# The recurrent layer's projections as one product each, its depthwise convolution moved to ScalarE and VectorE, and the routing of the next half set behind the jobs of this one

## The chip, the cores and the metric

The kernel runs on 1 core of one Trainium2 chip. The metric is the device time of one execution in microseconds (us). PE is TensorE, PEld its weight loads, DVE VectorE, ACT ScalarE, POOL GpSimd, SP SyncE.

## The reference

Four layers are applied to x, a tensor of 4 batches x 512 tokens x 128 channels: x = x + layer(layernorm(x)). They are a causal attention, a mixture of experts, a recurrent layer, and the same mixture of experts again. Cut to what the change touches:

```python
i_raw = causal_depthwise_conv(x @ Wi, conv_i)     # 4 taps for each channel
f_raw = causal_depthwise_conv(x @ Wf, conv_f)     # out += pad(x)[:, k:k+T] * w[:, k]
g_raw = x @ Wg
f = sigmoid(f_raw);  i = silu(i_raw) * (1 - f)
h_t = f_t * h_(t-1) + i_t                         # scan over the tokens
o = h * rsqrt(mean(h*h) + eps) * g_norm_weight * silu(g_raw)
return o @ Wo

# experts: softmax of 8 logits, top 2 of 8 with a bias, tokens sorted by expert
h = silu(xe @ w1[e]) * (xe @ w3[e]);  out = out + h @ w2[e] * m
```

## The kernel before

The program has a long first part (layer norm, attention) and then four rounds of 23 jobs, 92 jobs in all. A job is a tile of up to 128 routed rows of one expert. Round 0 and round 1 are the two halves (2 batches each) of the first expert layer, rounds 2 and 3 those of the second. A job J has a slot s = J mod 23 in its round m = J div 23.

Each engine runs a queue that is written out by hand. In a slot, TensorE does the two up products (`up_tensor`, L1263 and L1266, with moving rows of 352 columns), turns the hidden tile of the job before and the fetched rows of the job after (`turn_tensor_step`, L1229 and L1233), and does the down product of two jobs ago (`down_tensor`, L1279). ScalarE does the silu (L1333), the copy of the turned tiles (L1245) and the copy of the result (`take_out_scalar`, L1340, tile ysb). VectorE multiplies (`mix_vector`, L1394, tile hid). GpSimd stores the result row by row (`return_pool`, L1185) and fetches the rows of later jobs (`gather_pool`, L1177, tile tiled).

Behind this work of a job, each engine has other work of that slot (`between_tensor`, `between_scalar`, `between_vector`, `between_pool`). In rounds 1 and 2 this is, for the two batches b that the round before has finished: add the expert result to x, norm it, turn it (L212), the recurrent layer, norm the sum and turn it again; then the routing of the round to come (logits, softmax, top 2, ranks, slots, spread, lanes, number, ids, experts). The dict IN_LATER says in which slot each stage lies; where it gives two numbers, they are for the two batches. The ids at the end of the routing (tile id_in, L1111) are what `gather_pool` needs for the first rows of the next round; it needs the scaled rows as well, which ScalarE makes (`scale_scalar`, L1019) and SP stores to DRAM (`scaled_sync`, scaled_rows<-xT).

The recurrent layer projects with the convolution folded into the weights: `taps_vector` makes wtap, four weight matrices for each of F and I (column d scaled by tap k), and `project_tensor` adds up four products for each of the two, on shifted rows. The gate G is a fifth kind of product, into F's bank again, after tanh has read it:

```python
for d in range(CONV_K):
    ins = pe.matmul(ps[:, bank, d:T], wtap[:, k, CONV_K - 1 - d, :], xT[:, T * b:T * b + T - d],
                    start=(d == 0), stop=(d == CONV_K - 1))
```

`sigmoids_scalar` reads the banks (tanh L1493, silu L1495, silu of the gate L1497), `recur_vector` makes the scan (L1503, L1505, L1509, L1516), `squares_scalar` squares it (L1523), `finish_tensor` makes the output product and the sums of squares (L1534, L1538), `means_vector` and `rms_pool` the root, `output_vector` adds to x (L1557). `norm_root` on GpSimd makes the roots of the norms (L198).

GpSimd's queue is: return of job J, then the roots of its slot (`between_pool`), then every fetch whose job is due by `fetch_behind`.

## Time and profile before

| what | value |
|---|---|
| median of 3 runs | 636.25 us (635.26 to 636.29) |
| profiled execution, own time | 625.62 us |
| its span, first to last instruction | 623.9 us |
| PE busy | 490.5 us (79%) |
| DVE busy | 340.7 us (55%) |
| ACT busy | 323.0 us (52%) |
| POOL busy | 303.4 us (49%) |
| mean granted TensorE clock | 0.883 |

The profiled execution is 10.6 us shorter than the median of the runs. Times in the rows are from the span's start. Jobs start to be multiplied on VectorE at 261.9 us; from then on the start of instruction L1394 marks each job. A matmul on fp32 data stands as two records.

### The profile page before, as it was taken

What the parts mean: (1) busy time and instruction counts of PE and PEld (TensorE: products, weight loads), DVE (VectorE), ACT (ScalarE), POOL (GpSimd) and SP (SyncE); (2) the same over time, 40 slices, a digit from 0 to 9 for tenths busy, and PEclk for the clock granted to TensorE, in tenths of its full rate; (3) what the DMA queues carried; (4) which work ended last, traced back from release to release, by engine and by line L of the source; (5) the groups of instructions that cost most, each with busy time, mean ns of one, the idle gap of its engine ahead of it and who ended that gap; (6) DMA issues with size and microseconds to landing.
All of it is one profiled execution on the core that took longest, in us unless ns stands there. A gap on an engine that the chain in (4) does not pass through costs nothing. (4 is left out here: it accounts for less than half of the span.)

```text
span 623.9 us, 11448 instructions
## 1 busy us (share of the span) xinstructions
PE 490.5 (79%) x3845; PEld 340.1 (55%) x3861; DVE 340.7 (55%) x798; ACT 323.0 (52%) x620; POOL 303.4 (49%) x320
## 2 busy tenths in 40 slices
PE   2745889688778767888897989886898977689991
PEld 1423466456456445567574745664564566557771
DVE  4756978978977987353651434526243453613221
ACT  1552696658658767546752523455252345635540
POOL 3121465455544266646536671732575273367741
PEclk9895597969769598799997999988698999989996
DMA  5056244244249700201302210212311021232213
GB/s 139 5 125 107 69 86 81 68 87 78 72 93 278 142 11 22 74 22 44 105 26 60 90 43 5 35 25 81 106 47 35 6 36 28 86 114 85 52 39 113
DMA packets 36442, 44.01 MB, mean 71 GB/s; under 512 B 5900, under 2 KB 31012, under 8 KB 36388
## 3 DMA queue, kind: packets, MB, share of 16 engines
q1 hardware_dynamic: 30500, 31.22, 20.5%
q0 software_dynamic: 5888, 12.07, 7.9%
q8 instruction: 34, 0.56, 0.4%
q14 instruction: 20, 0.16, 0.1%
HBM read 26.43 MB, written 15.86 MB: 68 GB/s over the span
## 5 line engine op out<-in xcount | busy, mean ns | idle before, releaser
L1185 POOL DMA_INDIRECT token_out<-ysb,id_out x92 | 92.4, 1004 | 120.9 <-ACT ysb L1340 107.2
L1394 DVE TENSOR_TENSOR hid<-silu,ps 128x352 f32<-128x352 f32 x92 | 47.9, 520 | 157.8 <-PE ps L1266 118.3
L845 POOL TENSOR_TENSOR PP<-PP,E 128x512 f32<-128x512 f32 x64 | 84.2, 1316 | 99.9 <-ACT PP L799 99.8
L762 DVE TENSOR_SCALAR A<-ps 128x1024 int32<-128x1024 int32 x80 | 96.6, 1217 | 21.5 <-PE ps L669 20.9
L799 ACT ACTIVATE PP<-A,feps 128x1024 f32<-128x1024 f32 x80 | 92.0, 1150 | 30.2 <-DVE A L762 30.1
L1177 POOL DMA_INDIRECT tiled<-scaled_rows,id_in x92 | 90.4, 983 | 29.3 <-issue 22.0
L1263 PE MATMUL ps<-room,turned 128*128 x184 | 82.4, 531 | 23.1 <-ACT turned L1245 17.8
L1245 ACT ACTIVATE turned<-ps 128x512 f32<-128x512 f32 (+2 forms) x100 | 56.2, 562 | 58.7 <-PE ps L1233 52.5
L1279 PE MATMUL ps<-room,turned 128*128 x552 | 80.0, 282 | 2.4 <-ACT ysb L1340 2.2
L1333 ACT ACTIVATE silu<-ps 128x352 f32<-128x352 f32 x92 | 42.6, 463 | 72.9 <-PE ps L1263 72.9
L669 PE MATMUL ps<-QS,KS 96*128 96x128 bf16 (+2 forms) x448 | 59.8, 279 | 21.6 <-DVE A L762 14.6
L1266 PE MATMUL ps<-room,turned 128*128 x184 | 74.0, 486 | 0.0
L1279 PEld LDWEIGHTS ps<-room,turned 128*128 128x128 f32 x552 | 71.6, 198 | 3.8 <-issue 3.8
L669 PEld LDWEIGHTS ps<-QS,KS 96*128 96x128 bf16 x448 | 37.8, 112 | 35.4 <-issue 19.0
L1229 PEld LDWEIGHTS ps<-ident,hid 128*128 128x128 f32 x276 | 36.5, 145 | 25.5 <-issue 16.7
L1263 PEld LDWEIGHTS ps<-room,turned 128*128 128x128 f32 x184 | 28.8, 197 | 38.8 <-issue 38.6
L1266 PEld LDWEIGHTS ps<-room,turned 128*128 128x128 f32 x184 | 37.2, 202 | 21.6 <-issue 3.7
L1229 PE MATMUL ps<-ident,hid 128*128 128x128 f32 x276 | 46.8, 280 | 0.1
L808 ACT ACTIVATE E<-ps 128x512 f32<-128x512 f32 x64 | 38.0, 593 | 14.4 <-remote 9.9
L690 PE MATMUL ps<-QS,KS 6*128 6x128 bf16 x256 | 30.1, 249 | 19.4 <-ACT E L808 19.2
L690 PEld LDWEIGHTS ps<-QS,KS 6*128 6x128 bf16 x256 | 17.0, 105 | 34.1 <-ACT E L808 27.6
L1340 ACT ACTIVATE ysb<-ps 128x128 f32<-128x128 f32 x92 | 25.5, 277 | 14.5 <-PE ps L1279 9.4
(196 smaller groups left out, 667.6 us busy)
## 6 DMA issues: line engine op xcount, KB each, us to landing
QS<-parts SPq DMA_DIRECT2D x24, 192.0 KB
KS<-parts SPq DMA_DIRECT2D x24, 192.0 KB
parts<-room SPq DMA_DIRECT2D x32, 128.0 KB, 2.4
scaled_rows<-xT SPq DMA_DIRECT2D x8, 512.0 KB, 2.6
yb<-token_out SPq DMA_DIRECT2D x8, 512.0 KB, 4.3
room<-in_L_ffn_w_dram SPq DMA_DIRECT2D x2, 1408.0 KB, 14.0
tiled<-scaled_rows,id_in POOLq DMA_INDIRECT x92, 2.7
token_out<-ysb,id_out POOLq DMA_INDIRECT x92, 2.3
```

The lines of the kernel that those rows point to most:

```text
L669: return pe.matmul(bank[:, col:col + width], KS[0:96, slot, h, P * j:P * j + P], QS[0:96, slot, h, t0:t0 + width], start=True, stop=True)
L762: v.tensor_scalar(A[:, U % 3, :].bitcast(I32), ps[:, bank:bank + 2, :].rearrange("p k t -> p (k t)").bitcast(I32), 0x7fffffff, None, ALU.b ...
L799: a.activation(PP[:, G % 2, 2 * p:2 * p + 2, :].rearrange("p k t -> p (k t)"), A[:, U % 3, :], ACT.Square, bias=feps[:, G // NG:G // NG + ...
L845: g.tensor_tensor(w, w, E[:, hh % 4, :], MUL).then_inc(s_PD, 1)
L1177: g.indirect_dma_start(rows[:, J % ROWS, :], None, xs_d[m], bass.IndirectOffsetOnAxis(ap=id_in[:, m % 2, s:s + 1], axis=0)).then_inc(s_row ...
L1185: g.indirect_dma_start(yr_d[m], bass.IndirectOffsetOnAxis(ap=id_out[:, m % 2, s:s + 1], axis=0), ysb[:, J % OUTS, :], None).then_inc(s_ret ...
L1229: ins = pe.transpose(ps[:, BK_R, P * c:P * c + P], hid[:, J % 2, P * c:P * c + P], ident[:, :])
L1245: a.activation(turned[:, n % 2, c0:c1, :].rearrange("p c l -> p (c l)"), ps[:, BK_R, P * c0:P * c1], ACT.Copy).then_inc(s_t, 1)
L1263: pe.matmul(ps[:, BK_A, 0:HID], turned[:, n % 2, 3, :], w13[:, bass.ds(e, 1), 0, :].squeeze(1), start=True, stop=True).then_inc(s_AB, 1)
L1266: pe.matmul(ps[:, BK_B + J % 2, 0:HID], turned[:, n % 2, 3, :], w13[:, bass.ds(e, 1), 1, :].squeeze(1), start=True, stop=True).then_inc(s_ ...
L1279: ins = pe.matmul(ps[:, BK_Y, 0:P], turned[0:hw, n % 2, c, :], w2s[0:hw, bass.ds(e, 1), c, :].squeeze(1), start=(c == 0), stop=(c == len(H ...
L1394: v.tensor_tensor(hid[:, J % 2, 0:HID], silu[:, J % 2, :], ps[:, BK_B + J % 2, 0:HID], MUL).then_inc(s_hid, 1)
```

## The change

It has five parts.

1. `project_tensor` makes one product for each of F, I and G, on unscaled weights and unshifted rows: 3 matmuls for a batch where there were 9. G goes to the shared bank BK_X, so it needs no tanh before it. `taps_vector`, wtap and the broadcast of the tap weights go; cw is now [128, 2, 4].
2. The convolution is made from the products: ScalarE copies F and I with the last tap as scale (`taps_scalar`), VectorE adds the three others with one instruction each (`conv_vector`, a product of the PSUM bank with a tap plus the sum so far, 511, 510 and 509 columns). Tanh and silu of I then read SBUF.
3. The slots of rounds 1 and 2 change. The adds of x start in slot 4 instead of 5, the projections lie in slots 8 and 10, the scans in 10 and 13, the output products in 12 and 14, the second turn in 16 and 18. The routing starts in slot 19 instead of 16 and ends in slots 23 and 24, which have no job: they stand behind the last job of the round (LAST_SLOT).
4. GpSimd's roots move to other slots (those of the first norm from slots 4 and 5 to 2 and 3).
5. `fetch_behind` no longer spreads the first fetches of a round over the last jobs of the one before and the first of this: the fetches of slots 0 to 8 all come behind the return of the last job, and from then on one fetch goes behind each return.

```diff
-        cw = sb("cw", [P, 2, C, CONV_K])
-        wtap = sb("wtap", [P, 2, CONV_K, C])
+        cw = sb("cw", [P, 2, CONV_K])
...
-        IN_LATER = {'add x': (5, 6), 'stats x': (6, 7), 'apply x': (7, 8), 'turn x': (8, 9), 'project': (9, 10),
-                    'sigmoids': (9, 10), 'recur': (9, 10), 'squares': (10, 11), 'finish': (10, 11), 'means': (10, 12), 'out': (11, 13),
-                    'stats y': (12, 14), 'apply y': (13, 15), 'turn y': (14, 15),
-                    'logits': 16, 'softmax': 17, 'exp': 17, 'top': 18, 'first': 18, 'second': 19, 'ranks': 19, 'weigh': 20,
-                    'scale': (20, 21), 'slots': 20, 'spread': 21, 'lanes': (21, 22), 'number': 22, 'ids': 22, 'experts': 22}
-        ADDS_IN_LAST = (6, 7)
+
+        IN_LATER = {'add x': (4, 5), 'stats x': (5, 6), 'apply x': (6, 7), 'turn x': (7, 8), 'project': (8, 10), 'taps': (8, 10),
+                    'conv f': (8, 11), 'tanh': (9, 12), 'conv i': (9, 12), 'silu': (10, 13), 'recur': (10, 13), 'squares': (11, 14),
+                    'finish': (12, 14), 'means': (12, 14), 'out': (14, 15),
+                    'stats y': (14, 16), 'apply y': (15, 17), 'turn y': (16, 18),
+                    'logits': 19, 'softmax': 19, 'exp': 19, 'top': 20, 'first': 20, 'second': 21, 'ranks': 21, 'weigh': 21,
+                    'scale': (22, 23), 'slots': 22, 'spread': 23, 'lanes': (23, 24), 'number': 24, 'ids': 24, 'experts': 24}
+        LAST_SLOT = {0: JOBS, 1: 25, 2: 25, 3: JOBS}
+        ADDS_IN_LAST = (4, 5)
...
                 down_tensor(J)
+                for s in range(JOBS, LAST_SLOT[m]):
+                    between_tensor(m, s)
...
             for k, bank in enumerate((BK_F, BK_I)):
                 if b:
-                    pe.wait_ge((s_sg, s_si)[k], b)
+                    pe.wait_ge((s_cf, s_ci)[k], b)
                 if b == 2:
                     pe.wait_ge(s_xr, TB * (k + 1))
-                for d in range(CONV_K):
-                    ins = pe.matmul(ps[:, bank, d:T], wtap[:, k, CONV_K - 1 - d, :], xT[:, T * b:T * b + T - d],
-                                    start=(d == 0), stop=(d == CONV_K - 1))
-                ins.then_inc(s_raw, 1)
-            pe.wait_ge(s_th, b + 1)
-            pe.matmul(ps[:, BK_F, :], win[:, 2, :], xT[:, T * b:T * b + T], start=True, stop=True).then_inc(s_raw, 1)
...
+                pe.matmul(ps[:, bank, :], win[:, k, :], xT[:, T * b:T * b + T], start=True, stop=True).then_inc(s_raw, 1)
+            bank_x_tensor("gate", b)
+            pe.matmul(ps[:, BK_X, :], win[:, 2, :], xT[:, T * b:T * b + T], start=True, stop=True).then_inc(s_raw, 1)
...
+            for k, (bank, to) in enumerate(((BK_F, fg), (BK_I, ui))):
+                a.wait_ge(s_raw, 3 * b + k + 1)
+                a.activation(to[:, b % 2, :], ps[:, bank, :], ACT.Copy, scale=cw[:, k, CONV_K - 1:CONV_K]).then_inc(s_tap, 1)
...
+            for d in range(1, CONV_K):
+                tap = cw[:, k, CONV_K - 1 - d:CONV_K - d]
+                ins = v.scalar_tensor_tensor(to[:, b % 2, d:T], ps[:, bank, 0:T - d], tap, to[:, b % 2, d:T], MUL, ADD)
...
-            return J - ROWS if m == 0 else max(JOBS * m - 3 + s // 2, J - 9)
+            return J - ROWS if m == 0 else max(JOBS * m - 1, J - 9)
```

TensorE's queue, before, in the slot of round 1 with the first projection: the four shifted products of F, those of I (each ends with 509 columns), the gate, then the second turn of x.

```order
L1480 MATMUL ps<-xT,wtap 128x512 [waits s_wtap,s_xT]
L1480 MATMUL ps<-xT,wtap 128x511
L1480 MATMUL ps<-xT,wtap 128x510
L1480 MATMUL ps<-xT,wtap 128x509
L1480 MATMUL ps<-xT,wtap 128x512
L1480 MATMUL ps<-xT,wtap 128x511
L1480 MATMUL ps<-xT,wtap 128x510
L1480 MATMUL ps<-xT,wtap 128x509
L1484 MATMUL ps<-xT,win 128x512 [waits s_th]
L212 MATMUL ps<-ident,xh 128x128 [waits s_norm,s_xT]
```

The same place now:

```order
L212 MATMUL ps<-ident,xh 128x128 [waits s_norm,s_xT]
L212 MATMUL ps<-ident,xh 128x128 x3
L1496 MATMUL ps<-xT,win 128x512 [waits s_wh,s_xT]
L1496 MATMUL ps<-xT,win 128x512
L1498 MATMUL ps<-xT,win 128x512 [waits s_xT]
```

The turn of x stands ahead of the projection now, six of nine products are gone, and the wait for tanh with them.

ScalarE's queue at the end of round 1, before, from the silu of slot 21 to the first turned rows of round 2 (L1019 scales the rows of a half, L1010 makes the high part of the ids; of each, one piece is in slot 21):

```order
L1333 ACTIVATE silu<-ps 128x352 [waits s_hid,s_AB]
L1245 ACTIVATE turned<-ps 128x512 [waits s_yp,s_AB,s_tp]
L1340 ACTIVATE ysb<-ps 128x128 [waits s_ret2,s_yp]
L1019 ACTIVATE xT<-xh,wts 128x128 [waits s_wts]
L1019 ACTIVATE xT<-xh,wts 128x128 x7
L1010 ACTIVATE injobid<-injob,idhi 128x16x23 [waits s_eq]
L1333 ACTIVATE silu<-ps 128x352 [waits s_hid,s_AB]
L1245 ACTIVATE turned<-ps 128x384 [waits s_yp,s_AB,s_tp]
L1340 ACTIVATE ysb<-ps 128x128 [waits s_ret3,s_yp]
L1245 ACTIVATE turned<-ps 128x384 [waits s_yp,s_AB,s_tp]
L1340 ACTIVATE ysb<-ps 128x128 [waits s_ret4,s_yp]
L1340 ACTIVATE ysb<-ps 128x128 [waits s_ret5,s_yp]
```

The same end of the round now, from the silu of the last job:

```order
L1341 ACTIVATE silu<-ps 128x352 [waits s_hid,s_AB]
L1251 ACTIVATE turned<-ps 128x384 [waits s_yp,s_AB,s_tp]
L1348 ACTIVATE ysb<-ps 128x128 [waits s_ret3,s_yp]
L1025 ACTIVATE xT<-xh,wts 128x128 [waits s_wts]
L1025 ACTIVATE xT<-xh,wts 128x128 x7
L1251 ACTIVATE turned<-ps 128x384 [waits s_yp,s_AB,s_tp]
L1348 ACTIVATE ysb<-ps 128x128 [waits s_ret4,s_yp]
L1348 ACTIVATE ysb<-ps 128x128 [waits s_ret5,s_yp]
L1025 ACTIVATE xT<-xh,wts 128x128 [waits s_wts]
L1025 ACTIVATE xT<-xh,wts 128x128 x7
L1016 ACTIVATE injobid<-injob,idhi 128x16x23 [waits s_eq]
L1251 ACTIVATE turned<-ps 128x128 [waits s_tp]
```

The 16 scalings and the high part of the ids have moved behind the last silu, the second eight of them behind the last two result copies.

GpSimd's queue where round 0 ends and round 1 begins, before (L1185 returns, L1177 fetches, L198 a root of the norm):

```order
L1185 DMA token_out<-ysb,id_out 4992x128 x10
L1177 DMA tiled<-scaled_rows,id_in 128x128 x2
L1185 DMA token_out<-ysb,id_out 4992x128
L1177 DMA tiled<-scaled_rows,id_in 128x128 x2
L1185 DMA token_out<-ysb,id_out 4992x128
L1177 DMA tiled<-scaled_rows,id_in 128x128 x2
L1185 DMA token_out<-ysb,id_out 4992x128
L1177 DMA tiled<-scaled_rows,id_in 128x128 x2
```

Now:

```order
L1191 DMA token_out0<-ysb,id_out 4992x128 [waits s_y] x12
L1183 DMA tiled<-scaled_rows1,id_in 128x128 [waits s_tp,s_xs,s_id]
L1183 DMA tiled<-scaled_rows1,id_in 128x128 [waits s_tp] x8
L1191 DMA token_out1<-ysb,id_out 4992x128 [waits s_y]
L1183 DMA tiled<-scaled_rows1,id_in 128x128 [waits s_tp]
L1191 DMA token_out1<-ysb,id_out 4992x128 [waits s_y]
L1183 DMA tiled<-scaled_rows1,id_in 128x128 [waits s_tp]
L1191 DMA token_out1<-ysb,id_out 4992x128 [waits s_y]
L198 TENSOR_TENSOR lnr<-lnv,mhalf 128x4 [waits s_var]
```

The first fetch of the round has moved behind two more returns, nine fetches go in one row, and the pairs of fetches between the first returns are gone.

## Rows read from the trace of the kernel before

**Rows 1.** Windows, VectorE's L1394 alone: start:end, length, busy (x starts), clock.

```profile
554.28:607.40 53.12, 10.43 (x21) 1.00 0.26 67
```

**Rows 2.** Timeline, VectorE: start, length, instruction, [idle before it <- releaser].

```profile
338.01 0.52 DVE L1394 TENSOR_TENSOR hid<-silu,ps 128x352 f32<-128x352 f32 x1 [8.66 <-PE ps L1266]
...
408.82 0.52 DVE L1394 TENSOR_TENSOR hid<-silu,ps 128x352 f32<-128x352 f32 x1 [3.22 <-ACT silu L1333]
...
421.11 0.52 DVE L1394 TENSOR_TENSOR hid<-silu,ps 128x352 f32<-128x352 f32 x1
...
426.12 0.52 DVE L1394 TENSOR_TENSOR hid<-silu,ps 128x352 f32<-128x352 f32 x1 [3.06 <-PE ps L1266]
...
434.80 0.51 DVE L1394 TENSOR_TENSOR hid<-silu,ps 128x352 f32<-128x352 f32 x1
...
444.92 0.52 DVE L1394 TENSOR_TENSOR hid<-silu,ps 128x352 f32<-128x352 f32 x1 [5.51 <-PE ps L1266]
...
549.51 0.52 DVE L1394 TENSOR_TENSOR hid<-silu,ps 128x352 f32<-128x352 f32 x1 [5.58 <-PE ps L1266]
```

**Rows 3.** Timeline, TensorE, round 1: the first projection and what follows it.

```profile
366.87 7.01 PE L1480 MATMUL ps<-xT,wtap 128*128 128x512 f32 x16
...
374.57 0.60 PE L212 MATMUL ps<-ident,xh 128*128 128x128 f32 x4
```

**Rows 4.** Waits: engine, line, releaser: us in total, times, longest.

```profile
PE ps L212 <- DVE xh L205: 12.0, 5, 3.1
```

**Rows 5.** Groups by line: busy us, mean ns, then idle before.

```profile
L1394 DVE TENSOR_TENSOR hid<-silu,ps 128x352 f32<-128x352 f32 x92 | 47.9, 520 | 157.8 <-PE ps L1266 118.3 <-ACT silu L1333 39.3
...
L1509 DVE TENSOR_TENSOR_SCAN rec<-fg,ui 128x512 f32<-128x512 f32 x4 | 4.9, 1224 | 0.1
...
L1516 DVE SCALAR_TENSOR_TENSOR og<-rec,gnh,sg 128x512 f32<-128x512 f32 x4 | 3.0, 752 | 0.1
...
L1493 ACT ACTIVATE th<-ps 128x512 f32<-128x512 f32 x4 | 2.4, 597 | 11.6 <-PE ps L1480 11.6
```

**Rows 6.** Timeline, TensorE, round 1: the output product of a batch, and the next job.

```profile
390.10 1.06 PE L1534 MATMUL ps<-wout,og 128*128 128x128 f32 x8
...
392.06 0.84 PE L1263 MATMUL ps<-room,turned 128*128 x2
```

**Rows 7.** Timeline, round 1, routing on TensorE and ScalarE.

```profile
410.19 1.85 PE L984 MATMUL ps<-gwT,xT 128*128 128x8 f32 x16
...
414.76 1.28 ACT L1007 ACT_TABLE_LOAD   x1
...
427.75 2.43 ACT L1019 ACTIVATE xT<-xh,wts 128x128 f32<-128x128 f32 x8
...
433.40 0.62 ACT L1010 ACTIVATE injobid<-injob,idhi 128x368 bf16<-128x368 bf16 x1
```

**Rows 8.** Timeline, round 1, the end of the routing on VectorE, and the first fetch.

```profile
427.20 0.22 DVE L1072 COPY totE<-ps 128x64 f32<-128x64 f32 x1
...
429.23 0.27 DVE L1081 TENSOR_TENSOR base<-ps,cumE 128x64 f32<-128x64 f32 x1
...
431.05 0.28 DVE L1085 TENSOR_TENSOR Q<-oh,base 128x128 f32<-128x128 f32 x1
...
433.66 1.22 DVE L1101 TENSOR_TENSOR rest<-iolane,lane 128x1024 bf16<-128x1024 f32 x1
...
435.23 1.22 DVE L1101 TENSOR_TENSOR rest<-iolane,lane 128x1024 bf16<-128x1024 f32 x1
...
438.44 0.98 POOL L1177 DMA_INDIRECT tiled<-scaled_rows,id_in  x1 [2.32 <-DVE id_in L1111]
```

**Rows 9.** Timeline, GpSimd: the first fetch for round 1.

```profile
331.60 0.99 POOL L1177 DMA_INDIRECT tiled<-scaled_rows,id_in  x1 [0.30 <-issue]
```

**Rows 10.** DMA issues: queue, count, KB each, us from issue to landing.

```profile
scaled_rows<-xT SPq DMA_DIRECT2D x8, 512.0 KB, 2.6
```

**Rows 11.** Windows, the end of round 1: busy of PE, PEld, DVE, ACT, POOL, then clock.

```profile
435.00:445.00 10.00, 7.50 (x37) 5.10 (x37) 3.75 (x13) 1.79 (x5) 6.00 (x7) 0.60 0.17 58
```

More of the change, by code:

```diff
@@ L1311, in between_tensor @@
                     b = 2 * m - 2 + k
+                    if s == at["turn x"][k]:
+                        turn_x_tensor(2, b)
+                for k in range(2):
+                    b = 2 * m - 2 + k
                     if s == at["project"][k]:
                         project_tensor(b)
-                for k in range(2):
-                    b = 2 * m - 2 + k
-                    if s == at["turn x"][k]:
-                        turn_x_tensor(2, b)
                     if s == at["finish"][k]:
@@ L1354, in job_scalar @@
                 take_out_scalar(J)
+                for s in range(JOBS, LAST_SLOT[m]):
+                    between_scalar(m, s)
         def between_scalar(m, s):
@@ L1364, in between_scalar @@
                     b = 2 * m - 2 + k
-                    if s == at["squares"][k]:
-                        squares_scalar(b)
-                for k in range(2):
-                    b = 2 * m - 2 + k
-                    if s == at["sigmoids"][k]:
-                        sigmoids_scalar(b)
+                    if s == at["tanh"][k]:
+                        tanh_scalar(b)
+                    if s == at["silu"][k]:
+                        silu_in_scalar(b)
                     if s == at["turn x"][k]:
@@ L1374, in between_scalar @@
                     b = 2 * m - 2 + k
+                    if s == at["taps"][k]:
+                        taps_scalar(b)
+                    if s == at["squares"][k]:
+                        squares_scalar(b)
                     if s == at["turn y"][k]:
@@ L1403, in job_vector @@
             between_vector(m, s)
+            if s == JOBS - 1:
+                for s in range(JOBS, LAST_SLOT[m]):
+                    between_vector(m, s)
         def between_vector(m, s):
@@ L1427, in between_vector @@
                     b = 2 * m - 2 + k
-                    if s == at["means"][k]:
-                        means_vector(b)
+                    if s == at["conv f"][k]:
+                        conv_vector(b, 0)
+                    if s == at["conv i"][k]:
+                        conv_vector(b, 1)
+                for k in range(2):
+                    b = 2 * m - 2 + k
                     if s == at["out"][k]:
```

60 lines of the change are left out of this document (38 added, 22 removed).

## The prediction

> **What bounds the kernel now.** I read the starts of L1394 on VectorE first, since they are the clock of the job loop. In the last round, where nothing is added to the jobs, 21 starts lie in 53.12 us at a granted clock of 1.00, so a job takes 53.12 / 20 = 2.656 us [rows 1]. The reader is to see that the instruction itself takes 0.52 us and mostly waits for TensorE's L1266 [rows 5]: a plain job is set by TensorE's queue. Rounds 1 and 2 have as many jobs but take 444.92 - 338.01 = 106.9 us and 549.51 - 444.92 = 104.6 us [rows 2], against 23 x 2.656 = 61.1 us for plain jobs. The 89 us over that are all that this change can touch, and in round 1 they are split by the start of slot 16, after which the routing comes: 70.8 us for slots 0 to 15 (338.01 to 408.82) and 36.1 us from there to the first job of round 2 (to 444.92) [rows 2].
>
> In the first part TensorE is either busy or waits for one thing. The first projection holds its queue from 366.87 to 374.57, 7.70 us for nine products, 0.856 each [rows 3]. The waits view shows five waits for xh before L212, 12.0 us in all, the longest 3.1 [rows 4]: about 6 us a round in which no job runs. They have their root in GpSimd, which has two fetches between returns early in the round and so comes late to the roots of the norms. In the second part VectorE and ScalarE lead: chains of short instructions that jobs queue behind.
>
> **Slots 0 to 19, after.** Nineteen jobs are 19 x 2.656 = 50.5 us. On TensorE's queue are added: four turns of 0.60 (that of 374.57 in rows 3), 2.4 us; six products at 0.856, 5.1 us, where there were eighteen; two output products, each from 390.10 to 392.06, 1.96 [rows 6], so 3.9 us. Together 61.9 us.
>
> What else lies there, engine by engine:
> - The convolution is 12 new VectorE instructions a round, with one operand in PSUM and the other in SBUF. The trace has none of that shape. Below, they can't be under L1394, 352 columns with a PSUM operand in 0.52 us; above, I bound them by the scan's 1.22 us [rows 5]. I take 0.75, the same instruction over 512 columns in SBUF (L1516), since L1394 shows that a PSUM operand costs little. Three with their gaps are then 2.3 us, and with the 0.52 of the job 2.9 us in slots 9, 11 and 12, a little over a job's 2.656. Slots 8, 10 and 12 have 2.0 to 2.6 us more on TensorE, so VectorE catches up; the cost is nothing. At 1.22 the four convolutions take 5.8 us more, of which some 3 us would show.
> - ScalarE has four copies more a round at 0.60 (as L1493, from the same bank shape, rows 5), in the slots with the projections, where the extra 2.6 us of TensorE covers them. Nothing.
> - The scans: in slot 10 the scan is covered by the projection of the other batch. In slot 13 nothing covers it: silu of I is ready some 2.0 us behind the job's start, then come two instructions like L1516 and the scan, 0.75 + 1.22 + 0.75, so og is there 4.8 us behind the start. TensorE would reach the output product of slot 14 after 2.66 + 1.0 = 3.7. It waits 1.2 us, once a round: the only new wait that I find here.
> - The waits for xh go. GpSimd makes its nine fetches of 1.29 us (0.99 + 0.30, rows 9) in one go, 11.6 us, before the first result of the round is there (three slots after a first job that itself starts 6.5 us behind the first fetch); from then on it has one fetch and one return for a job, 2.6 us, and is in time for its roots, which moved ahead by two slots. Of 6 us a round I take the whole as gone; if they stay, 6 us a round come back.
> - Slow first jobs and small collisions: I allow 1.4 us, a choice.
>
> That is 61.9 + 1.2 + 1.4 = 64.5 us to the start of slot 19. Before, the same jobs took 70.8 + 3 x 2.656 = 78.8. The gain is 14.3 us in round 1. It agrees with its parts: twelve products fewer are 10.3, the waits 6.0, minus 1.2 new.
>
> **From slot 19 to the next round, after.** Slot 19 holds logits, softmax and exp. Logits on TensorE end 3.1 us after the start (1.85 long, rows 7), softmax adds 0.5, exp 0.3; its table load of 1.28 [rows 7] waits for nothing and is past by then, but the load back for silu is not: 1.28, and silu 0.5. The next job starts at 5.7. Behind so late a job the ten short instructions of the top 2, about 0.25 each (eight take 429.23 - 427.20, rows 8), give 3.0 us. Slot 21 has the other six, the ranks on TensorE behind them, then the products of the job: 3.9 us at the full clock; the slot that has this now shows 5.0 (421.11 to 426.12, rows 2). I take 4.4. The last job then starts 13.1 us behind that of slot 19.
>
> Behind the last job now stand two chains. VectorE: the rest of the job 0.55, slots 2.3 (427.20 to 429.50), spread 2.6 (431.05 to 433.66), two lanes of 1.22 [rows 8]: 8.0 us. ScalarE: its job work to 1.35, eight scalings 2.43, a copy 0.5, a result copy 0.3; the last down product waits for that one, 1.7 us, and its result copy; 6.6. Then eight scalings 2.43 and the high part 0.62 [rows 7]: 9.7 us. ScalarE is later. TensorE's numbering and VectorE's ids take 438.44 - 436.45 = 2.0, the fetch's own 0.26 in it [rows 8]; with half the numbering now unhidden, 2.5. The first fetch goes at 12.2 us. The store of the scaled rows, from 9.1 with 2.6 to land [rows 10], ends at 11.9, so it is as late as that. From first fetch to first job are 444.92 - 438.44 = 6.5 us. So 13.1 + 12.2 + 6.5 = 31.8 us, against 36.1 - 8.0 = 28.1 before: a loss of 3.7 us in round 1.
>
> **Sum.** A round takes 64.5 + 31.8 = 96.3 us. Round 1 gains 10.6, round 2 gains 104.6 - 96.3 = 8.3. Round 1 starts later: its ids are ready long before, but the first fetch, now at 331.60 [rows 9], comes behind two more returns, 1.3 us each, and the last result, 0.3: it loses 2.9. The rest (start, attention, round 0, round 3 and the final store) keeps its time; the eight wtap instructions and the broadcast of taps ran beside jobs of round 0. The net is 16.0 us: the span goes from 623.9 to 607.9. The profiled execution was 10.6 us below the median; I take the difference over to it: 636.25 - 16.0, some 620 us.
>
> **The clock.** Between 435 and 445 the granted clock is 0.60 with TensorE waiting most of the time [rows 11], so it is mostly at 1.2 GHz, and the first jobs of a round pay for it already. After the change TensorE has less to do and waits longer at this place. The Trainium skill, "TensorE: Matmul & The Clock Gate", section "HAM oscillation — how this bites in real kernels", says that pauses between bursts of matmuls let the gate throttle again, so that each burst starts cold. Rows 11 agree for the end of a round; what the rule would add is the fourth rival.
>
> **The rivals.**
> 1. The forecast: 614 to 626 us. Chance 0.50.
> 2. GpSimd stays late and the waits for xh stay. For it: with one fetch and one return a job it has only 0.05 us to spare, and now it is held at each root until VectorE has the variance. Against it: the backlog of the double fetches is gone. It gives back up to 12 us: 632; with half of it 626. Chance 0.15.
> 3. The convolution costs VectorE 1.2 us an instruction: about 3 us a round, 626 us. Chance 0.11.
> 4. The clock falls at one or two places more in slots 19 to 22 and in the tail, about 1.3 us for a job each (5.0 against 3.9 in the working of slot 21), and 3 us a round: 626. Chance 0.08.
> 5. The other side: the tail behind the last job. Each us on ScalarE's chain there is paid in full, in two rounds. The forecast has the first fetch 12.2 us behind the last job, where it is 3.6 now (434.80 to 438.44, rows 2 and 8). From about 20 us on, the change is slower: at 22 us it gives 640. For it: two scalings, two result copies and a store stand in series, and TensorE works at half clock among them. Against it: each piece has a measured length. Chance 0.09.
> 6. The change gives more: the routing slots are no longer crowded by turn and norm, and the tail is 2 us shorter: 612 or less. Chance 0.07.
>
> **How the numbers follow.** The runs of before spread by 0.16%, so 0.2%, 1.3 us, is about what can be told from no change. Cases 1 to 4 and 6 end faster, but for a sliver of case 2 that joins case 5 near the line: faster 0.88, same 0.03, slower 0.09. The range 612 to 632 us takes in case 2 at its full price and most of case 6, and leaves out case 5.
>
> **What would show it.** Of the steps: the start of slot 19 some 64 us after that of slot 0; no wait of 2 to 3 us of L212 for xh; the new VectorE instructions near 0.75 us; a wait of about 1 us before the second output product; the first fetch some 12 us behind the last job of rounds 1 and 2, released by ids or by the store; the first fetch of round 1 at about 334.5. The prediction fails if VectorE or GpSimd sets the pace in slots 8 to 16, or if the tail is much longer than its parts.

## The result, and the profile after

The changed kernel takes **606.08 us** (median of 10 runs, 599.64 to 610.08) beside 636.3 us of the kernel before (10 runs, 630.83 to 641.0): ratio 0.9522, 95% interval 0.9482 to 0.9562. A later series gave 608.96 us (6 runs) beside 631.54 (11 runs), ratio 0.9634 (0.958 to 0.9688). The ratios in this document use only those runs of a kernel that lie less than 1.5% above its fastest, while the medians use all runs, so the two can differ by some tenths of a per cent. The change is worth 22 to 30 us where 16.0 was forecast. 606.08 us lies below the forecast range of 612 to 632: the direction was right, the size was not.

The profiled execution spans 602.5 us (own time 604.27), at a mean granted clock of 0.857. TensorE is busy for 20.2 us less (490.5 to 470.3), about what 24 products of 0.856 us are, but its share of the span has hardly moved; VectorE has taken the convolution on.

```profile
PE 470.3 (78%) x3797; PEld 331.6 (55%) x3813; DVE 357.3 (59%) x814; ACT 328.8 (55%) x628; POOL 306.5 (51%) x320
```

Timeline of VectorE after the change, the multiply of a job (L1406 now; it answers to L1394 of [rows 2]): the starts of slots 0, 16, 19 and 22 of round 1, and of the first jobs of rounds 2 and 3.

```profile
340.98 0.52 DVE L1406 TENSOR_TENSOR hid<-silu,ps 128x352 f32<-128x352 f32 x1 [11.78 <-PE ps L1272]
...
394.50 0.51 DVE L1406 TENSOR_TENSOR hid<-silu,ps 128x352 f32<-128x352 f32 x1
...
402.78 0.52 DVE L1406 TENSOR_TENSOR hid<-silu,ps 128x352 f32<-128x352 f32 x1 [1.65 <-ACT silu L1341]
...
416.01 0.52 DVE L1406 TENSOR_TENSOR hid<-silu,ps 128x352 f32<-128x352 f32 x1 [2.45 <-PE ps L1272]
436.34 0.52 DVE L1406 TENSOR_TENSOR hid<-silu,ps 128x352 f32<-128x352 f32 x1 [7.48 <-PE ps L1272]
...
527.61 0.52 DVE L1406 TENSOR_TENSOR hid<-silu,ps 128x352 f32<-128x352 f32 x1 [7.05 <-PE ps L1272]
```

Round 1 is 436.34 - 340.98 = 95.4 us long, round 2 91.3 us. Slots 0 to 15 take 53.5 us where they took 70.8, and the way from slot 16 to the next round 41.8 where it was 36.1: the first half gains 17.3, the end of the round loses 5.7.

Waits after the change (engine, line, releaser: total us, times, longest), against [rows 4]:

```profile
DVE xh L205 <- POOL lnr L198: 9.1, 8, 2.1
...
PE ps L1572 <- DVE og L1554: 2.2, 2, 1.1
PE ps L212 <- DVE xh L205: 0.4, 2, 0.2
```

TensorE's 12.0 us of waiting for xh are 0.4, so rival 2 is out. Its one new wait within slots 0 to 19, before the second output product, is 1.1 us in each round (1.2 forecast). Behind the last job it now waits twice for the high part of the ids, which ScalarE makes last there, as the working had it:

```profile
PE ps L1005 <- ACT injobid L1016: 6.5, 2, 3.3
```

Groups by line, the new instructions on VectorE and ScalarE (busy, mean ns), against [rows 5]:

```profile
L1521 DVE SCALAR_TENSOR_TENSOR fg<-ps,cw,fg 128x511 f32<-128x511 f32 (+2 forms) x12 | 9.0, 748 | 4.9 <-ACT fg L1511 4.6
...
L1511 ACT ACTIVATE fg<-ps,cw 128x512 f32<-128x512 f32 x4 | 2.7, 687 | 0.9 <-PE ps L1496 0.7
L1530 ACT ACTIVATE th<-fg 128x512 f32<-128x512 f32 x4 | 2.5, 622 | 0.0
```

The instruction with one operand in PSUM costs 0.748 us, forecast at 0.75: rival 3 is out. ScalarE's copy with a tap as scale takes 0.687, not the 0.60 that I took from [rows 5].

### The profile page after: what moved, and what is told of

Its sections match the earlier page's. It is cut to its first block and busy times, and to the rows that moved or that the text cites. A ratio compares the mean times of both kernels' runs of the same rounds, so it can differ in the third digit from the quotient of the medians.

```text
span 602.5 us, 11375 instructions
## 1 busy us (share of the span) xinstructions
PE 470.3 (78%) x3797; PEld 331.6 (55%) x3813; DVE 357.3 (59%) x814; ACT 328.8 (55%) x628; POOL 306.5 (51%) x320
## 3 DMA queue, kind: packets, MB, share of 16 engines
q1 hardware_dynamic: 30500, 30.70, 21.4%
## 5 line engine op out<-in xcount | busy, mean ns | idle before, releaser
L1406 DVE TENSOR_TENSOR hid<-silu,ps 128x352 f32<-128x352 f32 x92 | 47.8, 520 | 142.5 <-PE ps L1272 114.7
L1183 POOL DMA_INDIRECT tiled<-scaled_rows,id_in x92 | 92.0, 1000 | 34.6 <-issue 31.9
L762 DVE TENSOR_SCALAR A<-ps 128x1024 int32<-128x1024 int32 x80 | 96.6, 1217 | 19.0 <-PE ps L669 18.7
L1269 PE MATMUL ps<-room,turned 128*128 x184 | 81.4, 525 | 19.2 <-ACT turned L1251 13.9
L1285 PE MATMUL ps<-room,turned 128*128 x552 | 79.2, 280 | 5.5 <-ACT ysb L1348 5.2
L1285 PEld LDWEIGHTS ps<-room,turned 128*128 128x128 f32 x552 | 70.5, 195 | 7.2 <-issue 7.2
L1272 PE MATMUL ps<-room,turned 128*128 x184 | 72.6, 477 | 0.0
L1235 PEld LDWEIGHTS ps<-ident,hid 128*128 128x128 f32 x276 | 36.1, 143 | 24.6 <-issue 14.3
L1269 PEld LDWEIGHTS ps<-room,turned 128*128 128x128 f32 x184 | 29.0, 196 | 36.0 <-issue 35.9
L1272 PEld LDWEIGHTS ps<-room,turned 128*128 128x128 f32 x184 | 36.6, 199 | 21.2 <-issue 3.0
L808 ACT ACTIVATE E<-ps 128x512 f32<-128x512 f32 x64 | 37.9, 592 | 13.4 <-remote 9.9
L1239 PE MATMUL ps<-ident,tiled 128*128 128x128 f32 x92 | 26.1, 284 | 17.0 <-DMA tiled<-scaled_rows,id_in 17.0
L690 PEld LDWEIGHTS ps<-QS,KS 6*128 6x128 bf16 x256 | 17.3, 106 | 32.3 <-ACT E L808 25.5
```

What stands on the lines that cost most here:

```text
L690: pe.matmul(dst[:, P * j:P * j + P], KS[96:102, slot, h, P * j:P * j + P], QS[96:102, slot, h, P * j:P * j + P], start=(j == 0), stop=Fals ...
L762: v.tensor_scalar(A[:, U % 3, :].bitcast(I32), ps[:, bank:bank + 2, :].rearrange("p k t -> p (k t)").bitcast(I32), 0x7fffffff, None, ALU.b ...
L1183: g.indirect_dma_start(rows[:, J % ROWS, :], None, xs_d[m], bass.IndirectOffsetOnAxis(ap=id_in[:, m % 2, s:s + 1], axis=0)).then_inc(s_row ...
L1235: ins = pe.transpose(ps[:, BK_R, P * c:P * c + P], hid[:, J % 2, P * c:P * c + P], ident[:, :])
L1269: pe.matmul(ps[:, BK_A, 0:HID], turned[:, n % 2, 3, :], w13[:, bass.ds(e, 1), 0, :].squeeze(1), start=True, stop=True).then_inc(s_AB, 1)
L1272: pe.matmul(ps[:, BK_B + J % 2, 0:HID], turned[:, n % 2, 3, :], w13[:, bass.ds(e, 1), 1, :].squeeze(1), start=True, stop=True).then_inc(s_ ...
```

## What other executions of both kernels show

One profile of each kernel says that 21.4 us went (623.9 to 602.5), the times say 22 to 30. So I profiled both again.

**The kernel before once more, timed and profiled** (no edit):

> The kernel before, unchanged, profiled anew. It asks why the change took 30 us from the timed runs (636.3 to 606.1) but 21.4 us from the profiled spans (623.9 to 602.5). Theory A: the first profile of before was a short execution, and a usual one has a span near 634 us; the 10 us more lie in rounds 1 and 2, where TensorE waits and the granted clock can fall at more places, so the new profile shows rounds of 110 us or more against 106.9 and 104.6. Rival B: the 10 us more lie in the first part (attention, 262 us at a clock of 0.80), which the change leaves alone, and then the change can't have taken them away. Rival C: profiling itself shortens the program, and the new profile is again near 624 us with rounds as before. The ratio should be 1.00.

**Third and fourth profile of before, second to fourth of after** (no edit):

> The changed kernel itself once more, as the reference of these runs and for a second profile. Theory A (the profile before the change was one of its short executions, and what varies from one execution to the next sits mostly in the waits that the change removed): the time comes out near 606 us, ratio to before 0.950 to 0.958; the second profile is within 3 us of the first (602.5), slots 0 to 19 take 60 to 62 us and the tails 19 to 20.5, the same within 1 us. Rival: executions of the changed kernel vary as much as those of before (some 13 us between two profiles), and then its first profile was only a lucky one.

> The kernel before the change, a third profile. Theory A: rounds 1 and 2 together take 211.5 us in the first profile and 219.2 in the second; the first is the short end, and this one lies at 214 to 220. Their extra time stands where TensorE comes out of a wait. Rival C: the first profile is usual and the second was an outlier: 211 to 213.

> The changed kernel, a third profile. Theory A: its rounds 1 and 2 together vary little, 186.6 and 189.7 us so far, this one 186 to 191; the first part (to the first job) varies from 261 to 267 us as in every kernel. Rival C: its rounds vary as much as those of before, by some 8 us.

> A fourth profile of the kernel before. As the third: rounds 1 and 2 together at 214 to 220 us by theory A, 211 to 213 by rival C.

> A fourth profile of the changed kernel. As the third: rounds 1 and 2 together at 186 to 191 us; the first fetch of round 1 about 12.3 us ahead of its first job, and slots 0 to 19 at 60 to 65 us.

Each line of this table is one profiled execution; the stages are read from the starts of the multiply, as above. "Slots 0-19" is from the start of slot 0 to that of slot 19, and the tail is from the start of a round's last job to the first job of the next round.

```
us                     span    first job  last job of round 0  slots 0-19      slots 19-22     tail            rounds
                                at        to round 1           R1     R2       R1     R2       R1     R2       1 + 2
before, 1st            623.9   262.0      9.2                  83.1   82.4     13.7   12.0     10.1   10.2     211.5
before, 2nd            637.0   266.5      9.3                  85.6   85.5     13.6   13.7     10.2   10.6     219.2
before, 3rd            633.4   271.2      9.2                  83.1   82.5     13.7   12.0     10.3   10.3     211.8
before, 4th            632.0   261.2      9.3                  85.6   85.6     13.6   13.6     10.1   10.9     219.4
after, 1st             602.5   261.8     12.3                  61.8   59.8     13.2   12.2     20.3   19.3     186.6
after, 2nd             607.0   263.3     12.2                  65.1   60.8     12.2   13.4     19.0   19.2     189.7
after, 3rd             600.8   258.8     12.3                  63.0   59.9     13.2   12.2     20.4   19.3     187.8
after, 4th             601.0   259.0     12.3                  62.9   59.9     13.1   12.2     20.4   19.4     187.8
forecast for after     607.9             12.1                  64.5   64.5     13.1   13.1     18.7   18.7     192.6
```

Timed alone, the unchanged kernel took 635.77 us (12 runs) beside 630.44 (23 runs) of its twin in the same series, ratio 1.0023 (0.9957 to 1.0088). Its runs reach from 620.41, at a mean granted clock of 0.882, to 639.95, at 0.852. So theory A holds in part. The first profile of before (own time 625.62, clock 0.883) was at the short end. Rounds 1 and 2 of before come in two kinds, 211.5 to 211.8 and 219.2 to 219.4 us, while those of the changed kernel stay within 186.6 to 189.7. But the third profile had the short kind and a long first part, and rival C's 211 to 213 came true there. When the first job comes varies from 258.8 to 271.2 us, in work that the change does not touch. In the four profiles of before the granted clock between 60 and 258 us is 0.79, 0.77, 0.74 and 0.79: the longest first part has the lowest.

Of the changed kernel I had expected too little spread. Its second profile was to be within 3 us of the first and is 4.5 longer, with 65.1 us for slots 0 to 19 of round 1 where I had expected at most 62, and the ratio was to be 0.950 to 0.958 and is 0.9634. The next two profiles kept their forecasts for rounds 1 and 2.

Where the two kinds part is seen in windows around slots 15, 16, 19 and 20 of round 2. First the short kind, profile one of before (window, length, busy of PE, PEld, DVE, ACT, POOL, then granted clock, DMA share, GB/s):

```profile
510.10:515.51 5.41, 2.29 (x15) 1.65 (x14) 1.66 (x6) 1.68 (x4) 4.52 (x5) 1.00 0.30 42
515.51:519.59 4.08, 4.08 (x33) 3.61 (x31) 0.52 (x1) 1.34 (x3) 1.48 (x2) 1.00 0.23 43
527.29:531.03 3.74, 1.90 (x11) 1.19 (x10) 1.77 (x7) 0.86 (x3) 1.01 (x1) 1.00 0.06 20
531.03:535.12 4.09, 3.56 (x24) 2.72 (x21) 3.03 (x12) 3.64 (x12) 0.97 (x1) 1.00 0.05 16
```

The same four windows in the second profile:

```profile
517.64:524.68 7.04, 3.90 (x14) 2.64 (x13) 1.66 (x6) 1.69 (x4) 5.02 (x5) 0.67 0.26 43
524.68:529.89 5.21, 5.21 (x33) 4.74 (x32) 0.52 (x1) 1.34 (x3) 0.99 (x1) 0.79 0.12 20
537.59:541.94 4.35, 2.51 (x10) 1.45 (x9) 1.76 (x7) 0.86 (x3) 1.01 (x1) 0.83 0.05 17
541.94:547.07 5.13, 4.35 (x24) 3.68 (x22) 3.02 (x13) 3.65 (x12) 1.02 (x1) 0.81 0.04 13
```

The instructions are the same. In the first window of each, TensorE stands still for the xh of the second turn, and as long in both. Its timeline there, profile one and then profile two:

```profile
513.61 0.63 PE L212 MATMUL ps<-ident,xh 128*128 128x128 f32 x4 [3.12 <-DVE xh L205]
```

```profile
521.16 1.09 PE L212 MATMUL ps<-ident,xh 128*128 128x128 f32 x4 [3.13 <-DVE xh L205]
```

Behind a pause of 3.12 us the four turns take 0.63 us, behind one of 3.13 they take 1.09. In the one execution the granted clock of the slot is 1.00 (2.4 GHz), in the other a mean of 0.67, so partly 1.2 GHz, and the four slots take 21.7 us instead of 17.3. In the changed kernel round 2 of the first profile shows 1.00 in slots 1 to 21, and round 1 in slots 2 to 20; round 1 of its second profile has 0.75 and 0.82 in slots 14 and 15, and the third and fourth have 0.73 to 0.80 there. The pauses of 3 us within slots 1 to 20 are no longer there, only shorter ones (the longest in the first profile, for og, 1.08 us; slot 21 has one of 1.84). So the clock still falls at times, but fewer slots pay for it. The first slot of round 1 is the other way: 4.1 us at a clock of 0.50 in all four profiles of after, 2.1 to 3.4 in those of before.

## The experiments on the parts

The stages of the profiles that follow, in the columns of the table above (one execution each):

```
us                          span    first job  last job of round 0  slots 0-19      slots 19-22     tail            rounds
                                     at        to round 1           R1     R2       R1     R2       R1     R2       1 + 2
after, old products         626.9   265.8      12.2                 73.3   71.4     12.2   12.2     19.7   18.5     207.3
after, old fetches          597.6   260.9      9.3                  61.1   62.1     13.2   12.2     19.0   17.7     185.3
before, roots earlier       624.8   266.7      9.4                  80.2   80.2     12.0   12.0     10.3   10.2     204.8
after, scalings in 22       605.0   263.6      12.2                 61.8   59.6     13.1   12.2     21.1   20.3     188.1
the same, old fetches       601.4   266.6      8.1                  62.3   62.3     12.2   12.2     17.6   18.0     184.5
the same, high part earlier 601.0   267.1      9.4                  62.4   61.1     12.2   12.9     16.9   17.7     183.2
```

**The new slots with the old products.** The edit puts wtap and the four shifted products back into the changed kernel and takes the copies and the convolution out:

```diff
-                pe.matmul(ps[:, bank, :], win[:, k, :], xT[:, T * b:T * b + T], start=True, stop=True).then_inc(s_raw, 1)
+                for d in range(CONV_K):
+                    ins = pe.matmul(ps[:, bank, d:T], wtap[:, k, CONV_K - 1 - d, :], xT[:, T * b:T * b + T - d],
+                                    start=(d == 0), stop=(d == CONV_K - 1))
+                ins.then_inc(s_raw, 1)
```

> The changed kernel with parts 1 and 2 undone: four shifted products for F and for I on TensorE again, no copies of taps on ScalarE, no convolution on VectorE; the new slots, roots and fetches stay. If the twelve products of 0.856 us in a round set the end, as the prediction has it, it is 2 x 10.3 = 20.6 us slower than the changed kernel, near 627 us where that has 606, and some 1.5 per cent below before. Rival: the new slots and fetches alone make most of the gain, and the products are partly hidden; then it is less than 10 us above the changed kernel. It may be a little less than 20.6, since VectorE has 9 us less to do in a round.

Measured: 631.51 us (10 runs), ratio to before 1.0047 (0.9978 to 1.0115); profile 626.9. Its rounds take 105.1 and 102.1 us, 207.3 together, 20.6 more than in the first profile after (186.6) and 19.3 more than the mean of four. Slots 8 and 10 of round 1, which hold the products, take 10.1 and 10.0 us instead of 5.0 and 4.8. The eight products of slot 8 on TensorE:

```profile
369.15 7.01 PE L1496 MATMUL ps<-xT,wtap 128*128 128x512 f32 x16
```

So twelve products fewer in each of two rounds are worth 19 to 21 us by the profiles, as the working has it (2 x 10.3), and nothing on VectorE or ScalarE eats that. What is left of the change in this kernel is parts 3 to 5 together: new slots, roots and fetches. They bring 5 us by the profiles (rounds 215.5, the mean of the four profiles of before, to 207.3, and 3.0 lost at the start of round 1) and nothing that the times can tell: between these two it stays open. No run has the single products in the old slots.

**The old rule for the fetches in the changed kernel.**

```diff
-            return J - ROWS if m == 0 else max(JOBS * m - 1, J - 9)
+            return J - ROWS if m == 0 else max(JOBS * m - 3 + s // 2, J - 9)
```

> The changed kernel with the old rule for fetches (two fetches between the first returns of a round, the first fetch of round 1 behind the return of slot 20). If the backlog on GpSimd was the root of the waits for xh, they come back: up to 6 us a round, minus 2.9 us at the start of round 1, so 3 to 9 us slower than the changed kernel. Rival: the roots, two slots earlier in GpSimd's queue now, were what cured it; then it is 2 to 3 us faster, by the earlier first fetch of round 1 alone.

Measured: 600.27 us (4 runs), ratio 0.9558 (0.9466 to 0.965); profile 597.6, 4.9 us under the first profile after. The waits for xh do not come back as 12 us: L212 waits 3.1 us in all (0.4 with the new rule), and slots 5 to 8 take 14.9 us instead of 13.4 in both rounds:

```profile
PE ps L212 <- DVE xh L205: 3.1, 4, 1.3
```

From the last job of round 0 to the first of round 1 it is 9.3 us again, 3.0 less, and the tails are 19.0 and 17.7, 1.3 and 1.6 less. 3.0 + 2.9 - 3.0 (slots 5 to 8 of both rounds) is 2.9; another 1.4 lies in the first slots of the rounds, where the granted clock differs (the first slot of round 1 takes 2.12 us at 0.93 here, 4.13 at 0.50 in the first profile after). So by the profiles the fifth part of the change is a loss of some 3 to 5 us; the intervals of the times (this ratio and 0.9522 or 0.9634 of the changed kernel) overlap, and cannot tell it. My reason for the part (it frees GpSimd for the roots) holds for 1.5 us a round, and not for the 6 that I had given it, as the next one shows.

**One edit in the kernel before: the roots of the first norm a slot earlier.**

```diff
-                if s == 4:
+                if s == 3:
...
-                if s == 5:
+                if s == 4:
```

> The kernel before the change with one edit: GpSimd's two roots of the first norm stand a slot earlier in its queue (slots 3 and 4 where they were 4 and 5). Nothing else: old products, old slots, old fetch rule. Theory R: the waits for xh came from the root standing one slot too late in GpSimd's queue against its variance, and not from the double fetches; then the start of slot 8 behind that of slot 7 falls from 7.1 us to about 4, the waits of L212 for xh from 12 us to about 6 or less, and the kernel is 4 to 8 us faster than before (ratio 0.987 to 0.994). Theory P, that of the prediction: GpSimd is late through its backlog, so the root comes hardly earlier, the gap stays over 6 us, and the time stays within 2 us.

Measured: 622.21 us (4 runs) beside 631.54, ratio 0.9844 (0.9788 to 0.99), so 9.9 us (6 to 13) for two numbers, where I had expected 4 to 8. L212 waits for xh 6.7 us where it was 12.0. What is left is nearly all two pauses of 3.1 us in slot 15, one in each round, before the second turn, whose roots did not move:

```profile
PE ps L212 <- DVE xh L205: 6.7, 4, 3.1
```

The start of slot 8 comes 4.6 us behind that of slot 7 (7.1 before), and rounds 1 and 2 take 102.5 and 102.3 us. That is 204.8 against 215.5, the mean of the four profiles of before: 10.7 less, 5.1 of it in slot 7. The rest lies in slots where the instructions are the same and the clock is not: 2.5 us in slots 8 and 9, and some 3 more in slots 15, 16, 19 and 20. That the roots are the cause is shown for slots 7 to 9 only: the later slots are read from a single profile, and two profiles of before had slots 15 to 20 of round 2 at 1.00 without the edit. Windows of slots 8 and 9 of round 2, first in the kernel before (first profile):

```profile
471.45:473.77 2.32, 2.32 (x8) 1.60 (x7) 1.55 (x6) 0.55 (x2) 1.97 (x2) 0.50 0.12 35
473.77:485.11 11.34, 11.34 (x43) 6.53 (x42) 3.53 (x7) 4.00 (x8) 3.99 (x5) 0.97 0.09 29
```

and with the roots a slot earlier:

```profile
471.09:473.41 2.32, 2.29 (x15) 1.51 (x14) 1.56 (x7) 1.41 (x4) 1.98 (x2) 1.00 0.13 35
473.41:483.29 9.88, 9.88 (x36) 5.31 (x35) 3.52 (x6) 3.12 (x6) 5.94 (x7) 1.00 0.17 46
```

The turn of xh at the end of slot 7, first before, then with the roots earlier:

```profile
470.27 0.63 PE L212 MATMUL ps<-ident,xh 128*128 128x128 f32 x4 [2.80 <-DVE xh L205]
```

```profile
469.91 0.63 PE L212 MATMUL ps<-ident,xh 128*128 128x128 f32 x4 [0.23 <-DVE xh L205]
```

Before, L212 starts after a pause of 2.80 us, the clock of slot 8 is 0.50 (1.2 GHz), and slot 9 pays 1.46 us; with the roots earlier the pause is 0.23 us and the clock stays at 1.00. Slots 16, 19 and 20 show 1.00 too in this run (slot 15 0.75). The rule of the Trainium skill cited in the prediction ("TensorE: Matmul & The Clock Gate", section "HAM oscillation — how this bites in real kernels"), that a burst after a pause starts cold, agrees with these rows, and with seven of the eight rounds in the four profiles of before: there slot 8 is at 0.50 to 0.57. It does not hold each time: in round 1 of the first profile the same pause (2.79 us) is followed by a slot 8 at 1.00, and slot 9 takes 9.88 us. I had held the rule against the change, for the tail; within the round it spoke for it.

Theory R holds against P for the larger part. In the kernel before GpSimd was indeed without a pause ahead of the root:

```profile
357.67 1.21 POOL L1185 DMA_INDIRECT token_out<-ysb,id_out  x1 [0.30 <-issue]
359.18 0.97 POOL L1177 DMA_INDIRECT tiled<-scaled_rows,id_in  x1 [0.31 <-issue]
360.46 0.98 POOL L1185 DMA_INDIRECT token_out<-ysb,id_out  x1 [0.30 <-issue]
361.46 1.04 POOL L198 TENSOR_TENSOR lnr<-lnv,mhalf 128x4 f32<-128x4 f32 x1
```

(timeline of GpSimd, round 1). But what costs most is the place of L198 in this queue, one return and one fetch (2.6 us) or more too far back. How full the queue is costs the 1.5 us a round of the experiment before this one. The new fetch rule with the roots in their old place was not run.

Both experiments speak of the first norm's waits. The two pauses of 3.1 us before the second turn, half of the 12.0, are gone in the changed kernel and do not come back there with the old fetches, so they went through the new slots or the new places of the roots; which of the two isn't separated.

Set beside the run with the old products this gives a second result. The roots alone bring 10.7 us by profile in the old kernel, while parts 3 to 5 together, roots among them, bring only 5 in the changed one. What the new slots and the new fetches add to the roots is thus nothing, or a loss, by these profiles. The effects were measured in different kernels and need not add up.

**Scalings in slot 22, alone, with the old fetches, and with the high part of the ids ahead of the last result copy.**

```diff
-                    'scale': (22, 23), 'slots': 22, 'spread': 23, 'lanes': (23, 24), 'number': 24, 'ids': 24, 'experts': 24}
+                    'scale': (22, 22), 'slots': 22, 'spread': 23, 'lanes': (23, 24), 'number': 24, 'ids': 24, 'experts': 24}
```

> The changed kernel with both scalings of the rows in slot 22, ahead of the last two result copies, where the second stood behind them. In the profile after, the first fetch of round 2 comes 13.3 us behind the last job and waits for the store of the second half of the scaled rows, which ScalarE finishes 9.1 us behind that job. With the second scaling straight behind the first it is finished 6.5 us behind the job. If the store is what the fetch waits for, then the fetch comes at 10.5 to 11 us, VectorE's ids being next, and the kernel is 2 x 2.5 = 5 us faster. Rival: the last two down products, now later, hold TensorE's queue ahead of the numbering, and the gain is under 1 us.

> The changed kernel with the old rule for the fetches of a round and all scalings in slot 22 (those of the second batch too), so nothing of the scalings stands behind the last result copies. Theory: in the run with the scalings alone in slot 22 the first fetch went out a us earlier but met the 512 KB load of the next batch on the DMA engines, which took it back; with the old rule of the fetches the returns and so that load come later, and both savings stay. The tails fall from 20.3 and 19.3 to about 18 and 17, one us under those of the run with the fetch rule alone; profile near 595.5, time 597 to 599 us, ratio 0.948 to 0.955. Rival: ids and lanes on VectorE are the longer chain, and the tails are those of the run with the fetch rule alone (19.0, 17.7).

> The run before this one with one thing more: ScalarE makes the high part of the ids ahead of its last result copy of the round, not behind it. Theory: ScalarE's chain (last copy, scalings, high part) ends behind VectorE's lanes and holds the ids; each us on it is paid in full, so this saves 0.6 to 0.9 us a round, 1.2 to 1.8 us in all against the run before. Rival: VectorE's lanes end last, and nothing is saved (under 0.4 us).

Alone it brought nothing where 5 us were expected: 606.92 us (4 runs), ratio 0.9609 (0.9506 to 0.9712), profile 605.0, tails 21.1 and 20.3. The first fetch of round 2 was expected 10.5 to 11 us behind the last job and goes at 12.2 (13.3 in the changed kernel), since the ids themselves come at 11.9. Behind the last job of round 1 in the changed kernel (stores of scaled rows, load yb for the next layer norm, the ids, first fetch, first turned rows):

```profile
420.09 5.38 SPq L1170 DMA_DIRECT2D scaled_rows<-xT  x2
...
426.10 0.82 SPq L1204 DMA_DIRECT2D yb<-token_out  x2
...
427.62 0.18 DVE L1117 TENSOR_SCALAR id_in<-idf 128x23 uint32<-128x23 f32 x1
...
429.27 0.99 POOL L1183 DMA_INDIRECT tiled<-scaled_rows,id_in  x1 [4.72 <-issue]
...
433.12 0.28 ACT L1251 ACTIVATE turned<-ps 128x128 f32<-128x128 f32 x1 [7.48 <-PE ps L1239]
```

and with the scalings in slot 22:

```profile
429.27 0.18 DVE L1117 TENSOR_SCALAR id_in<-idf 128x23 uint32<-128x23 f32 x1
429.56 0.80 SPq L1204 DMA_DIRECT2D yb<-token_out  x2
429.72 0.99 POOL L1183 DMA_INDIRECT tiled<-scaled_rows,id_in  x1 [1.71 <-DVE id_in L1117]
...
435.49 0.28 ACT L1251 ACTIVATE turned<-ps 128x128 f32<-128x128 f32 x1 [8.20 <-PE ps L1239]
```

In the changed kernel the fetch goes 1.47 us behind the end of the ids. The second store of scaled rows is the likely reason, though the trace names no releaser: it is issued at 425.1 and takes 3.4 us to land, beside the yb load (the first of the two, without that load, takes 2.6, as in [rows 10]). With the scalings earlier the fetch goes 0.27 us behind the ids, but the yb load (512 KB) starts just ahead of it, and the first rows are turned 5.77 us behind the fetch instead of 3.85. With the old fetch rule the returns of the last slots, and so the yb load, come behind the first fetches: in that run with both edits the fetch goes at 427.04 and the rows are turned at 430.31, 3.27 us, and the load only at 435.96:

```profile
427.04 0.99 POOL L1183 DMA_INDIRECT tiled<-scaled_rows,id_in  x1 [8.74 <-DVE id_in L1117]
...
430.31 0.28 ACT L1251 ACTIVATE turned<-ps 128x128 f32<-128x128 f32 x1 [5.71 <-PE ps L1239]
```

Both edits: 602.47 us (4 runs), ratio 0.9507 (0.9439 to 0.9575), profile 601.4, tails 17.6 and 18.0. I had expected 597 to 599 us, a profile near 595.5 and tails of 18 and 17; the tails together are 1.1 us shorter than with the old fetches alone (19.0 and 17.7), half of what was expected. With the high part moved as well: 601.4 us (4 runs), ratio 0.95 (0.9436 to 0.9564), tails 16.9 and 17.7; that is 1.0 us in the profile, less than the 1.2 to 1.8 expected, and 1 us in the times, which they can't tell. In this series it is the fastest version, 7.6 us below the changed kernel (608.96). The old fetch rule alone, in another series, is as fast (600.27, ratio 0.9558, the intervals overlap), so no more can be told of the last two edits than what the tails show.

## Why the prediction was wrong

Point by point:

- **The products (10.3 us a round): right.** 9.7 to 10.3 by experiment.
- **The waits for xh (6.0 a round): size right, cause mostly wrong.** They went. For the half before the first turn it was mostly the roots' place in the queue (2.6 us a round), with 1.5 us a round in slots 5 to 8 for the double fetches once the roots stand early. The half before the second turn went with the new slots and roots. What was missing is the price behind such a wait: some 1.3 us a round that slot 9 loses to the clock.
- **VectorE 0.75, the new wait 1.2, round 1 starting 2.9 later, slots 19 to 22 at 13.1: right.** Measured 0.748, 1.1, 3.0, and 12.9 and 12.5 as means of rounds 1 and 2. Rival 4 came in small: in three of four profiles slot 21 of round 1 is at a clock of 0.75 or 0.76 and takes 4.8 to 4.9 us, where it takes 3.85 at 1.00.
- **Slots 0 to 19 at 64.5: too long.** Means 63.2 and 60.1. A turn holds TensorE 0.44 and not 0.60 (364.81 to 365.25 after), since I took a length with a pipelined end, and an output product 1.71 where it was 1.96 in the kernel before (380.29 to 382.00). And inserted work starts in a pause of the plain job: the down product at 562.44 has its next job's product at 563.38, 0.94 us later; with three products between, 372.10 to 375.35, it is 3.25. So 2.31 us were added for 2.57 of products. These three make up 1.7 us a round. Round 2 did not need the allowance of 1.4 either, and another 1.3 us of its 4.4 stay open. Round 1 needed it: its slots 0 to 2 take 9.6 to 11.9 us, where three plain jobs are 8.0.
- **The tail at 18.7: too short.** Means 20.0 and 19.3, most likely through the store and the load that meet. In round 1 of the first profile the first fetch goes 13.3 us behind the last job (12.2 forecast), and from there it is 7.1 us to the first job (6.5). The working had the store only just covered: 9.1 + 2.6 is 11.7 and not the 11.9 that stands there, and the store took 3.4.
- **These terms together:** rounds 1 and 2 forecast at 192.6, measured 188.0 (mean of four), so the sum was 4.6 too long. The span of 607.9 was forecast; the runs' median of 606.08 answers to a span of 604.3.
- **The step that failed** is the last of the sum: "The profiled execution was 10.6 us below the median; I take the difference over to it". 607.9 and the 1.7 around the span are 609.6; the carried difference made it 620.0. Of the error of 13.9 us it is 10.4, the sum 3.5. The difference is no constant beside the kernel: the profile after lies only 1.8 us below its median, and the profile of before was a short execution. Against the mean of four profiles of before (631.6 us) it is 7.7 us short: 4.0 in rounds 1 and 2, which come in two kinds by whether the clock fell where TensorE had just waited, 3.3 in the first part, and the rest in round 3. So of the 10.4 some 4 us are shown to be variation in stages that the change rebuilt. The 3.3 are variation that it did not touch, and the remaining 3 stay open.
- **The time fell into the band of rival 6 (612 or less), but not by its means:** slots 19 to 22 are 0.2 to 0.6 us shorter than forecast, but the tails came out longer and not 2 us shorter. That the time lies there is luck.
- **Two small slips in the working:** 4.8 - 3.7 is 1.1 and not 1.2, and twelve instructions at 1.22 instead of 0.75 are 5.6 us more and not 5.8.

So the rounds lost 215.5 - 188.0 = 27.5 us by the means, of which 3.0 are given back at the start of round 1: some 24 us, between the two timed series (22.6 and 30.2). I had counted 18.9 in the rounds: 4.0 of the difference is that I started from 211.5, 4.6 that the new rounds are shorter. Why the two series of runs differ by more than their intervals stays open; the first part, which varies by 10.0 us between the profiles of before and by 4.6 between those of after, may have a share in it.

## What to carry to other kernels

When a profiled execution is some per cent off the median, don't carry the difference over as a constant: profile again, ask which stretches vary (here those where TensorE comes out of a wait, and the first part) and whether the change removes them. A short instruction at the wrong place in a full in-order queue can be paid twice, as the wait and as the clock behind it; look there before changing what fills the queue. In a tail where nothing hides anything, a load for later work that starts beside the first fetch can cost as much as an instruction on the chain (here some 2 us, argued from three runs and not tested by moving the load alone).

## What the runs showed of the hardware

- A copy on ScalarE with a per-partition scale takes 687 ns where the plain form from the same bank shape takes 597 [rows 5]. The Trainium skill, "ScalarE: Activation LUTs", section "What ACT_TABLE_LOAD costs", gives some 93 ns for each such operand; the difference of 90 ns agrees. From SBUF, with no such operand, a tanh takes 622.
- An instruction of VectorE with a per-partition scalar and two tensors takes 748 ns over 509 to 511 columns with one tensor in PSUM, and 752 over 512 with both in SBUF [rows 5]: the PSUM operand cost nothing here. With a constant in place of the per-partition scalar (L1505, both tensors in SBUF) it was 692 in the kernel before.
- The clock after the same pause isn't the same from one execution to the next: slot 15 of round 2 at 1.00 in 5.41 us, or at 0.67 in 7.04.
- An indirect fetch, from its start to the first turned rows: 5.77 us with a 512 KB load of another queue started 0.2 us ahead of it, 3.85 with the load 3.2 us ahead, 3.27 with none until later.
